# A two-layer gated cross-attention kernel: the order of shared-expert additions, of the first routed chunks, and of the last stage's passes is changed

**Profiler page.** The page is one execution under the profiler, slowest core; times in us unless marked ns, Lnnn a source line. Parts: engine busy times, 40 slices in busy tenths (PEclk is TensorE's granted clock), DMA queues, the critical chain, the costliest instruction groups (busy, mean ns, idle before and its releaser), DMA issues. The chain is left out here.

```text
span 1023.3 us, 20750 instructions
## 1 busy us (share of the span) xinstructions
PE 914.8 (89%) x6594; PEld 712.8 (70%) x6601; DVE 772.1 (75%) x1516; ACT 563.6 (55%) x1090; POOL 359.6 (35%) x506
## 2 busy tenths in 40 slices
PE   3889999999798889999899999999999999986775
PEld 1555555555687778888678888888888888863554
DVE  5688888884477635775688888888888888785885
ACT  1168888876344424665444555555555555544774
POOL 4102222112107500000655444444554444355760
PEclk9999999999789999999899999999999999998999
DMA  5255554543125321553300000000000010000001
GB/s 174 75 166 170 162 162 156 160 126 98 53 78 167 122 83 52 156 177 118 98 17 16 6 27 26 26 26 26 26 26 26 26 31 1 0 1 1 21 26 36
DMA packets 63212, 75.31 MB, mean 74 GB/s; under 512 B 11155, under 2 KB 52068, under 8 KB 63140
## 3 DMA queue, kind: packets, MB, share of 16 engines
q1 hardware_dynamic: 60068, 66.00, 20.7%
q0 software_dynamic: 3072, 8.39, 2.5%
HBM read 40.35 MB, written 21.10 MB: 60 GB/s over the span
## 5 line engine op out<-in xcount | busy, mean ns | idle before, releaser
L521 ACT ACTIVATE a_probs<-a_p 128x512 f32<-128x512 f32 x256 | 140.1, 595 | 54.5 <-PE a_p L313 52.4
L400 DVE TENSOR_REDUCE a_mx<-a_p 128x4 f32<-128x1024 f32 x128 | 153.2, 1219 | 14.6 <-PE a_p L291 14.6
L313 PE MATMUL a_p<-a_stack 32*128 32x256 f32 x512 | 92.6, 328 | 16.3 <-ACT a_probs L521 13.3
L313 PEld LDWEIGHTS a_p<-a_stack 32*128 32x128 f32 x512 | 60.5, 184 | 62.1 <-ACT a_probs L521 43.4
L1896 ACT ACTIVATE c_sq<-c_pj 128x512 f32<-128x512 f32 x77 | 45.9, 596 | 78.2 <-PE c_pj L1447 77.3
L1522 PE MATMUL c_out<-c_late_hi,c_o_hi 128*128 128x256 f32 x256 | 86.0, 336 | 0.7 <-DVE c_o_lo L1705 0.7
L2065 POOL DMA_INDIRECT c_gathered<-results_dram,index x32 | 34.1, 1065 | 146.5 <-DMA results_dram<-kept_row_y 138.8
L2039 POOL TENSOR_TENSOR c_rms<-c_ms,c_half_neg 128x4 f32<-128x4 f32 x80 | 81.1, 1013 | 12.2 <-POOL c_ms L2036 0.6
L2044 POOL TENSOR_TENSOR c_probs<-c_probs,c_inv 128x512 f32<-128x512 f32 x64 | 66.3, 1036 | 32.8 <-DVE c_inv L1700 32.8
L291 PE MATMUL a_p<-a_stack 31*128 31x256 f32 x512 | 67.6, 348 | 7.0 <-DVE a_mx L400 4.1
L1523 PE MATMUL c_out<-c_late_lo,c_o_hi 128*128 128x256 f32 x256 | 72.2, 282 | 0.0
(11 more groups left out here) (399 smaller groups left out, 2649.1 us busy)
## 6 DMA issues: line engine op xcount, KB each, us to landing
a_stack<-a_split SPq DMA_DIRECT2D x48, 256.0 KB
stage<-in_mix_w_dram SPq DMA_DIRECT2D x19, 384.0 KB, 3.3
stage<-in_att_w_dram SPq DMA_DIRECT2D x10, 512.0 KB, 4.0
rows_dram<-a_zeros SPq DMA_DIRECT2D x13, 384.0 KB, 3.6
two_xn<-rows_dram SPq DMA_DIRECT2D x39, 128.0 KB, 2.5
results_dram<-kept_row_y SPq DMA_DIRECT2D x39, 128.0 KB, 1.7
a_bit_f<-in_bit_w_dram SPq DMA_DIRECT2D x12, 256.0 KB, 3.1
c_bits<-in_bit_w_dram SPq DMA_DIRECT2D x12, 256.0 KB, 2.8
```

The source lines that it names most:

```text
L313: last = nc.tensor.matmul(p2[k % 2][:, c * D:(c + 1) * D], stacks[n % SLOTS][rows, g, 1, c * P:(c + 1) * P], stacks[n % SLOTS][rows, g, 0, ...
L400: nc.vector.tensor_reduce(out, p1[pair][:].rearrange("p (i c s) -> p i c s", i=2, c=2), AX.X, ALU.max, negate=True).then_inc(s["max_done"], 1)
L521: nc.scalar.activation(probs[g % 2][:, j, :, :].rearrange("p c t -> p (c t)"), p2[k % 2][:], ACT.Exp).then_inc(s["exp_done"], 1)
```

**Starting point.**

| what | value |
|---|---|
| device time, median of 3 runs | 1031.58 us (1027.86 to 1031.6) |
| time of the profiled execution | 1025.28 us |
| its span in the trace | 1023.3 us, mean granted TensorE clock 0.976 |
| PE busy | 914.8 us (89%) |
| PEld (weight load, beside PE) busy | 712.8 us (70%) |
| DVE busy | 772.1 us (75%) |
| ACT busy | 563.6 us (55%) |
| POOL busy | 359.6 us (35%) |

**Computes.**

```python
x = x + jnp.tanh(g_xattn[0]) * _L0_xattn_ref(_layernorm(x, axis=-1), ctx_2048, mask, mask, Wq, bq, Wk, bk, Wv, bv)   # 16 heads of 8 channels
x = x + jnp.tanh(g_ffn[0]) * _L0_ffn_ref(_layernorm(x, axis=-1), ...)      # 8 experts of 176, top 2, and a shared expert of 704
x = x + jnp.tanh(g_xattn[1]) * _L1_xattn_ref(_layernorm(x, axis=-1), ctx_2048, Wq, Wk, Wv, Wo, q_norm_w, k_norm_w)   # 16 heads of 128, 4 KV heads
x = x + jnp.tanh(g_ffn[1]) * _L1_ffn_ref(_layernorm(x, axis=-1), w_gate, w_up, w_down)

# _L0_ffn_ref
shared = silu(x @ sh_gate_w.T) * (x @ sh_up_w.T) @ sh_down_w.T
top_v, top_i = top_k(softmax(x @ router_weight.T), 2); top_v = top_v / top_v.sum(-1)
out = sum over chosen e of top_v * (silu(gate_e) * up_e @ down_proj[e].T)
out = out + sigmoid(x @ shared_gate_w.T) * shared

# _L1_ffn_ref: three linear maps of this form
def _bitlinear(x, w):
    xq = _act_quant(_rmsnorm(x))    # rows scaled by 127 / max|x|, rounded, scaled back
    wq = _weight_quant(w)           # -1, 0, 1 by the mean |w|
    return xq @ wq.T
return _bitlinear(silu(_bitlinear(x, w_gate)) * _bitlinear(x, w_up), w_down)
```

**Patch.** In the expert stage the first four chunks are taken out of the loop: two up projections run ahead of the turn of the last group, the router's choice of two experts is placed between chunks, and from the second group on VectorE adds the shared expert's rows to x at the start of its step instead of at its end. The six weight pieces that are split between row tiles are split in four quarters each, one quarter per tile. In the second attention the start, the order inside a pass, and the drain are re-ordered, and 23 instead of 18 idle matmuls run at the start. In the last stage the rounded rows are kept in float32 as value plus a large constant, so that GpSimd does one operation less and ScalarE subtracts the constant as it empties the turned rows; VectorE's step is re-ordered, with the addition of y further up; the late columns are dealt out over six passes as a generator; and PE's loop is written out.

The diff, cut to its core (the re-ordered lines inside VectorE's attention pass and ScalarE's matching orders are left out):

```diff
             logits(0)
             turn(2)
             logits(1)
+            up(0)
+            up(1)
+            turn(3)
             logits(2)
-            turn(3)
+            up(2)
             logits(3)
-            for m in range(TOTAL):
+            up(3)
+            down(0)
+            for m in range(AHEAD_CHUNKS, TOTAL):
                 up(m)
-                if m == 2:
+                if m == AHEAD_CHUNKS:
                     count()
-                if m >= 2:
-                    down(m - 2)
+                    down(1)
+                down(m - 2)
                 if m == SHARED_CHUNKS + 2:
...
-            def split_att(k):
-                dve.wait_ge(shared["att_hi"], k + 1)
-                nc.vector.tensor_tensor(early_weight(shared, "lo", k), att_stage(k), early_weight(shared, "hi", k).bitcast(F32),
-                                        ALU.subtract).then_inc(shared["att_lo"], 1)
+            def split_att(k, quarter):
+
+                cols = slice(quarter * D, (quarter + 1) * D)
+                if quarter < 3:
+                    dve.wait_ge(s["att_part"], 3 * k + quarter + 1)
+                else:
+                    dve.wait_ge(shared["att_hi"], k + 1)
+                one = nc.vector.tensor_tensor(early_weight(shared, "lo", k)[:, cols], att_stage(k)[:, cols],
+                                              early_weight(shared, "hi", k)[:, cols].bitcast(F32), ALU.subtract)
+                if quarter == 3:
+                    one.then_inc(shared["att_lo"], 1)
...
+            split_weights(2)
+            hidden(0)
+            split_weights(3)
+            hidden_low(0)
+            hidden(1)
             split_low(3)
+            hidden_low(1)
+            hidden(2)
             choose()
+            split_weights(4)
+            hidden(3)
             choose_two()
-            for m in range(TOTAL):
+            split_weights(5)
+            hidden_low(2)
+            picked_weights()
+            for m in range(AHEAD_CHUNKS, TOTAL):
+                n, j = chunk_of(m)
+                if n and j == 2:
+                    add_shared(n - 1)
                 if m + 2 < CHUNKS:
                     split_weights(m + 2)
                 hidden(m)
-                if m:
-                    hidden_low(m - 1)
-                if m == 2:
+                hidden_low(m - 1)
+                if m == 4:
                     block_runs()
-                if m == 3:
+                if m == 5:
                     expert_starts()
-                if m == 4:
+                if m == 6:
                     places()
-                if m == 5:
+                if m == 7:
                     owners()
-                if m == 6:
-                    picked_weights()
-                if m == 7:
                     shares()
-                n, j = chunk_of(m)
-                if n and j == 2:
-                    add_shared(n - 1)
...
-                if i >= 5 and (i - 5) % 4 == 0 and i < 5 + 4 * EARLY:
-                    split_att((i - 5) // 4)
+                if 5 <= i < 5 + 4 * EARLY:
+                    split_att((i - 5) // 4, (i - 5) % 4)
...
-WARM = 18
+WARM = 23
...
                 if do_a and not begun:
                     project(a, 0)
-                if do_b and before:
-                    project_out(b.plus(-1), 3)
                 if do_a:
                     project(a, 1)
                 if not begun:
                     score(b, 1)
+                if do_b and before:
+                    project_out(b.plus(-1), 3)
                 if do_a:
                     project(a, 2)
                 if do_b:
...
             project(first, 0)
             project(first, 1)
+            transpose_k(first, False)
             for i in range(WARM):
                 nc.tensor.matmul(sc[1][:], weight("hi", 0, 0, P), weight("hi", 0, 0, 512), start=True, stop=True)
             wait(pe, s["xn_done"], 1)
             turn_first(xn, 0, tr[1]).then_inc(s["x_tr"], 1)
             project(first, 2)
             project(first, 3)
-            transpose_k(first, False)
             project(first, 4)
...
             b = fixed(B - 1)
-            score(b, 1)
+            for i in range(1, HPK):
+                score(b, i)
+            transpose_p(b, 0, False)
             project_out(b.plus(-1), 3)
-            score(b, 2)
-            transpose_p(b, 0, False)
-            score(b, 3)
             weigh(b, 0)
             transpose_p(b, 1, False)
             weigh(b, 1)
+            transpose_p(b, 2, False)
             project_out(b, 0)
-            transpose_p(b, 2, False)
-            project_out(b, 1)
             transpose_p(b, 3, False)
             weigh(b, 2)
             weigh(b, 3)
+            project_out(b, 1)
             project_out(b, 2)
...
             def combine(b):
-                wait(dve, s[f"y_in{b.parity}"], 32 * (b.half + 1))
+                if b.is_number(0):
+                    wait(dve, s["y_first"], 16)
+                else:
+                    wait(dve, s[f"y_in{b.parity}"], 32 * (b.half + 1) - (16 if b.parity == 0 else 0))
                 for k in range(2):
+                    if b.is_number(0) and k:
+                        wait(dve, s["y_in0"], 16)
                     wait(dve, s["comb_done"], 4 * b.number + k)
...
-                nc.vector.tensor_scalar(rows["first_xq"][:, b, :], part, ROUND, ROUND, ALU.add, ALU.subtract)
+                nc.vector.tensor_scalar(rows["first_xq"][:, b, :], part, ROUND, None, ALU.add)
...
-            split_weights(EARLY, PIECES - 1)
+            sum_squares(first, 0)
+            scale(first, 0)
+            dve.wait_ge(s["eps_done"], 4)
+            evacuate_k(first)
             combine(first)
             normalise(first)
-            sum_squares(first, 0)
             wait(dve, s["x_hi"], 1)
             split_first(0, tr[1]).then_inc(s["x_lo"], 1)
+            split_weights(EARLY, EARLY + 1)
             combine(fixed(1))
-            scale(first, 0)
             normalise(fixed(1))
             sum_squares(first, 1)
-            split_weights(PIECES - 1, PIECES)
-            dve.wait_ge(s["eps_done"], 4)
-            evacuate_k(first)
+            split_weights(EARLY + 1, EARLY + 2)
             sum_squares(first, 2)
             scale(first, 1)
             sum_squares(first, 3)
...
             shift(b, 0)
+            total(b, 0)
             split_out(b.plus(-1), 3)
-            total(b, 0)
             shift(b, 1)
+            shift(b, 2)
+            total(b, 1)
+            shift(b, 3)
+            total(b, 2)
+            add_out(b.plus(-1))
+            total(b, 3)
+            split_out(b, 0)
+            split_out(b, 1)
             ranges()
-            total(b, 1)
-            add_out(b.plus(-1))
-            shift(b, 2)
-            total(b, 2)
-            shift(b, 3)
-            split_out(b, 0)
-            total(b, 3)
-            split_out(b, 1)
             row_statistics(b.plus(-1))
             quantisers()
             split_out(b, 2)
...
             gather(0)
+            root(fixed(0), 0)
             gather(1)
             deviation(0)
             gather(2)
-            root(fixed(0), 0)
             deviation(1)
...
-    xq = sb("xq", [P, B, D], BF16)
+    xq = sb("xq", [P, B, D])
...
-    x_tr = ps("x_tr", 2 * P, BF16)
+    x_tr = ps("x_tr", 2 * P)
     y_ps = ps("y", 512)
 
-    ROUND_STEPS = 3
+    ROUND_STEPS = 2
...
-                    last = nc.tensor.transpose(x_tr[:, kc * P:(kc + 1) * P], src[:, b.number, kc * P:(kc + 1) * P], ident[:])
+                    last = nc.tensor.transpose(x_tr[:, kc * P:(kc + 1) * P], src[:, b.number, kc * P:(kc + 1) * P], ident_f[:])
...
             def step(b, one=True, behind=2):
                 if one:
-                    product(b.plus(1))
-                scales(b)
+                    product(b.plus(1), 0)
+                bound(b)
+                if one:
+                    product(b.plus(1), 1)
+                invert(b)
+                if behind > 1:
+                    add_y(b.plus(-2))
+                steps_of(b)
                 quantise(b)
                 if one:
                     largest(b.plus(1))
-                if behind > 1:
-                    add_y(b.plus(-2))
-
-            product(fixed(0))
+
+            for half in range(2):
+                product(fixed(0), half)
             largest(fixed(0))
-            for n in range(4):
+            for n in range(2):
                 step(fixed(n), behind=n)
+            paired_loop(dve, 2, READY_ROWS - 1, step)
             dve.wait_ge(s["late_done"], 1)
-            paired_loop(dve, 4, B - 2, step)
+            for n in range(READY_ROWS - 1, B - 2):
+                step(fixed(n))
             step(fixed(B - 2))
             step(fixed(B - 1), one=False)
             for n in range(B - 2, B):
                 wait(act, s["xt_ready"], b.number + 1)
                 wait(act, s["u_ready"], 2 * (b.number - 1))
...
```

(95 more changed lines are left out.)

72 lines of the change are left out of this document (38 added, 34 removed).

**Estimate beforehand.** PE was taken as busy almost throughout, with time won only where it idles or its order is tied to one other engine. 9 + 2 + 1 + 3 + 6 + 4 = 25 us of 1031.6, less 2: 1008.6, range 998 to 1019.

**Outcome.** Change in run time: -2.3%.

The changed kernel takes 1006.67 us (median of 4 executions, 1005.73 to 1007.38); the kernel before takes 1029.72 us (4 executions, 1027.54 to 1031.6). The ratio is 0.9773, with a 95% interval of 0.9746 to 0.98.

A forecast was written before the change was run, and what follows sets the result against it.

The forecast's parts named there:

- Shared rows first: Expert stage, down projection: adding the shared-expert rows first hides PE's 10.2 us wait behind the up projection; 9 us won.
- Chunks ahead of the last turn: Expert stage's start: two up projections fill PE's 2.5 us wait, but the count of routed rows waits; 2 us net.
- Attention pass: Second attention's loop: PE is busy 275.65 of 280 us, so the new order there can give nothing much.
- case for slower: Attention loop: the reordered pass makes PE wait 2.2 us more in each of 14 passes, 31 us; near 1040 us; slower 0.02.
- Start and drain: Second attention: 4.7 of 16 us are idle at the drain; 3 us won there together with the new start.
- Late columns: Last stage's start: GpSimd's late columns hold the chain from 934.69 to 940.95 us; dealing them over six passes wins 6 us.
- Adding y earlier: Last stage's later passes: VectorE, busy 35.88 of 40 us, bounds them; half its idle tenth over some 80 us, 4 us.
- 2 us allowance: Row transposes that become float32: 2 us taken off the summed gain.
- weight quarters: Attention pieces in quarters only smooth row steps that hardly wait; 1 us won.
- dropped rounding step: Last stage: dropping it frees GpSimd, which is not the limit there; no gain of its own in the sum.

**Why the prediction was right, and where its terms were not.**

The forecast was 1009 us, and 1006.67 us were measured. The sum was right, but its parts were not, and they cancelled, so that the number came out by luck: by the traces the second attention came out 18 us worse than the 3 us forecast for it, and the expert stage and the last stage together 13 us better than the 20 us forecast for them. (The rest of the difference is that the profiled execution of before, 1025.28 us, lies 4 us under the median.)

**The main cause.** The kernel became 23 us faster mainly because VectorE does two additions earlier that PE waits for: that of the shared expert's rows to x, and that of y, the last stage's down projection, to x. With the addition of y alone put back at the end of VectorE's step of the last stage, the changed kernel took 1018.2 us instead of 1006.7; with the addition of the shared expert's rows alone put back at the end of its step, it took 1020.4 us. The traces put 10.0 us of the first and 13.4 us of the second loss into the stage concerned. By the traces the change made the last stage 17.3 us shorter and the expert stage 15.5 us, while the second attention became 15.2 us longer.

**Shared rows first: 9 us forecast; right in mechanism.** The prediction said that PE waits 10.2 us for the addition and that nearly all of it could be hidden behind the up projection. PE's waits for it fell from 10.2 us in three to 3.5 us in one. Undone alone, it cost 13.8 us, more than the term: the waits were 12.9 us, 9.4 more than in the changed kernel, and in the stretches after two of them the granted clock was 0.72 and 0.66, where the changed kernel has one such stretch with 0.83.

**Chunks ahead of the last turn: 2 us forecast; not shown alone.** The prediction took a 2.5 us wait to be filled and a new wait for the choice of experts to eat part. Both are in the trace: the first is gone, the new one is 1.8 us. But from 263 to 289 us PE was busy 24.6 of 26 us instead of 21.4, and its granted clock was 0.80 instead of 0.61: with the hole filled, it came back to full speed earlier, which the forecast had left out. What that is worth by itself stays open. From the stage's start to the first tile of routed rows the kernel won 12.0 us, against 11 us forecast for the chunks and the early addition together; with the addition alone put back this part took 1.6 us more than before the change.

**Attention pass: "can give nothing much"; the step that failed.** The prediction looked at PE, busy 275.65 of 280 us, and took that for a limit from both sides: little to win, so little to do. But a full engine can still be made to wait. VectorE now reduces and shifts the second scores before it scales the next batch's key (c_kn). It reads the key from the buffer (c_pj) into which PE's next projection goes, so PE can't go on until the key is scaled. In one pass of the changed kernel, from the timeline:

```profile
723.96 1.06 PE L1534 MATMUL c_sc<-c_k_t,c_q_t 128*128 128x128 f32 x8
...
725.05 0.69 DVE L1730 TENSOR_REDUCE c_top<-c_sc 128x4 f32<-128x512 f32 x1
...
725.87 0.69 DVE L1733 TENSOR_TENSOR c_probs<-c_sc,c_top 128x512 f32<-128x512 f32 x1
...
726.48 0.68 DVE L1719 TENSOR_TENSOR c_kn<-c_pj,c_rms 128x512 f32<-128x512 f32 x1
...
727.21 0.50 PE L1481 MATMUL c_pj<-early_hi,c_in_hi 128*128 128x512 f32 x1 [0.77 <-DVE c_kn L1719]
```

The two score operations stand in front of the key, and PE idles 0.77 us until it comes. Over 15 passes these waits were 13.1 us, one of 3.1 us and the others some 0.7 us each. With this order of VectorE's operations alone put back, the changed kernel took 995.8 us, 10.9 us less. The prediction's case for slower was of this kind, a new wait in each pass, but with 2.2 us a pass, not 0.7.

**Start and drain: 3 us won was forecast for both; the start lost.** The drain gained about what was idle in it (1.5 us idle in 16 us instead of 4.7). At the start PE now waits 2.9 us for the first scaled key, and the 23 idle matmuls behind that wait took 8.0 us, in a stretch with a granted clock of 0.67; PE comes to the rows that they were to bridge to 3.2 us after these are ready, and the rows are ready 2 us later after the stage's start, since VectorE works on the first key ahead of them. With the old start alone put back, the kernel took 1001.9 us, 4.7 us less, and the second attention by the traces 8.6 us less. The forecast did not follow the start's chain of waits at all.

**Late columns: 6 us forecast; right in mechanism, too large.** The prediction said that they hold the chain on GpSimd when the stage begins. With them computed in one piece again, VectorE waited 5.1 us for GpSimd's first inverse root, the first rounding came 5.2 us later, and the kernel took 1011.1 us, 4.4 us more, of which 3.1 lie in the last stage. Dealt out, they slow the passes that carry them: two of the first six took 5.1 and 4.9 us.

**Adding y earlier: 4 us forecast; mis-sized.** The step was that VectorE, busy 35.88 of 40 us, bounds a pass, so that no more than its idle tenth can be won. Twelve passes, from one addition of y to the next, took 57.4 us before (4.78 each) and 50.8 us after: 4.05 us each from 970 us on, and 4.4 us on the mean before that, beside the late columns. With the addition of y alone put back, the twelve took 56.8 us, and the last stage 10.0 us more. In a pass of 4.77 us only about 0.5 us was idle, and 0.72 us were won. Two things broke the bound. First, the wait for y ran in a ring: VectorE's addition released PE's down projection, behind which stood the transposes and the next gates, behind those ScalarE, and behind ScalarE VectorE's next product; with the addition of y alone late, PE waited 15.1 us for it and VectorE 2.4 of 40 us for ScalarE's gate, against 2.1 and 0.0 in the changed kernel. An addition 2 us earlier in the step opened the ring. Second, busy time isn't a floor: VectorE's operations kept their lengths (product 747 and 740 ns, largest value 1209 and 1209, rounding 797 and 795), yet its busy time in a pass fell from 4.28 us (0.897 of 4.77) to 3.85 us (0.952 of 4.05), for operations that don't depend on one another overlap by some 0.1 us where they meet, dependent ones don't, and the old order had four small scale operations in a row, most of them dependent. (Both kinds of meeting are in the lines above: the shift at 725.87 us starts 0.13 us after the end of the reduction that it needs, the scaling of the key at 726.48 us 0.08 us before the end of the shift, which it doesn't need.) How much of the gain is this and how much the ring was not tried apart, since the addition of y is itself a long operation that now stands between small ones; with the halves of the product left in their new places and only y late, nothing of the 10 us remained.

**Left open.** The 2 us allowance for row transposes that become float32 was not tried alone: a transpose took 273 ns instead of 219, 1.7 us of PE's time over the stage's 32, in a stage where PE is not the limit. The weight quarters and the dropped rounding step were not tried alone either. The waits of PE in the row tiles fell from 2.5 us to 0.6, in keeping with the 1 us that was forecast for the quarters, and the row tiles as a whole took 3.6 us less.

**What to carry to other kernels.**

When an operation moves ahead in one engine's queue, look up what it now stands in front of and who waits for that: the scaling of a key put behind two score operations on VectorE cost PE some 0.7 us in each pass, 10.9 us in all, in a stage that looked full. Put first in a step what another engine waits for, and fill behind it with what nobody does. A sum that comes out right proves none of its terms; the starts of the stages in the two traces show in a minute which of them cancelled.

**What the runs showed of the hardware that was not expected.**

**VectorE's rounding beside GpSimd.** The 128x1024 rounding took 0.75 us alone and longer when a GpSimd operation that had begun before it ran beside it: 1.12 us in the lines below, up to 1.21. Timeline of the kernel with y's addition late:

```profile
988.43 0.61 POOL L2456 TENSOR_TENSOR d_xq<-d_xs,rows_magic 128x256 f32 x1 [0.21 <-POOL d_xs L2452]
...
988.48 1.12 DVE L2345 TENSOR_SCALAR d_hq<-d_h,d_hqs 128x1024 f32<-128x1024 f32 x1
```

In the changed kernel the last eight of the 16 roundings don't overlap that GpSimd operation and take 0.75 us, and seven of the first eight overlap it and take 0.82 to 1.21 us; which of the two happens hangs on the order of the step. Where the rounding began first, it kept its length, and the GpSimd operation took longer, 1.16 us instead of 0.61 in the kernel before:

```profile
942.59 0.75 DVE L2300 TENSOR_SCALAR d_hq<-d_h,d_hqs 128x1024 f32<-128x1024 f32 x1
942.65 1.16 POOL L2398 TENSOR_TENSOR d_xs<-d_xs,rows_amax 128x256 f32<-128x256 f32 x1 [0.22 <-POOL d_xs L2394]
```

The Trainium skill, GPSIMD Engine Reference, section Specifications, says that GpSimd's SBUF interfaces are shared with VectorE, and names contention with some kinds of VectorE instruction; the trace agrees for this one, with the 0.37 us above (1.12 for 0.75).

**The clock around the idle matmuls.** PE's idle matmuls took 8.00 us for 23 (0.35 us each) in the changed kernel and 4.25 us for 18 (0.24 us each) with the old start put back. So PE ran part of the 23 at the lower of its two levels, 1.2 and 2.4 GHz. The stretches with the granted clock, in the changed kernel

```profile
478.00:484.00 6.00, 5.77 (x16) 4.71 (x17) 2.88 (x7) 0.00 (x0) 3.18 (x5) 0.50 0.15 44
```

and with the old start

```profile
475.00:478.00 3.00, 2.62 (x6) 2.13 (x7) 2.64 (x4) 2.71 (x3) 1.89 (x2) 0.50 0.34 89
480.00:484.00 4.00, 3.83 (x17) 2.81 (x15) 1.09 (x3) 2.82 (x4) 2.09 (x4) 1.00 0.38 114
```

The clock fell in both, at a time when PE had stood idle for 2.9 us in the changed kernel, and twice for about 1 us with the old start; the 2.9 us wait is therefore not needed for a fall. What differs is where the slow stretch lies, under the idle matmuls or under the projections ahead of them. The Trainium skill, TensorE: Matmul & The Clock Gate, section What's actually happening, has the throttled state as the default that activity releases; the trace agrees, in that the clock was back at 1.00 from 485 us, after PE had worked at 0.50 from 478 to 484 us.
